# Prefix scan in three regions of 256 tokens, and ScalarE reading x and delta out of PSUM, in a macaron FFN / Mamba / FFN layer on eight cores

## The chip, the cores and the metric

The kernel runs on the 8 cores of one Trainium2 chip. Each core gets one chunk of 256 tokens of its own and up to 768 tokens before it (1024 in all, zero padded at the front), and there is no traffic between cores. The metric is the device time in microseconds of the slowest core. PE is the matmul engine (TensorE), DVE is VectorE, ACT is ScalarE, POOL is GpSimd, SP issues the DMAs.

## The reference

```
x = x + 0.5 * ffn(layernorm(x))
x = x + mamba(layernorm(x))
x = x + 0.5 * ffn(layernorm(x))

ffn(x):    top-2 gate over 8 experts, out = sum_e cw[e] * (gelu(x @ W1[e] + b1[e]) @ W2[e] + b2[e]), then layernorm, gamma, beta
mamba(h):  x, z = split(h @ in_proj)                    # 256 inner channels, 128 model channels
           u = silu(conv4(x) + conv_b)
           dt_low, B, C = split(u @ x_proj)             # 64, 16, 16
           dt = softplus(dt_low @ dt_proj + dt_bias)
           h_t = exp(dt_t * A) * h_(t-1) + dt_t * B_t * u_t      # 16 states a channel, A = -exp(A_log)
           y_t = sum_n h_t * C_t + D * u_t ;  return (y * silu(z)) @ out_proj
```

All is float32; 2 sequences of 1024 tokens, 128 channels.

## The kernel before

**Tiles and passes.** The 8 token tiles of 128 are worked in six FFN passes. Passes 0 to 3 are the first FFN over pairs of tiles (0,1), (2,3), (4,5), (6,7); passes 4 and 5 are the second FFN over the core's own tiles 6 and 7. A step `w1 f e m` is a quarter of expert e's first matmul in pass f (in passes 0 to 3 three matmuls, since each operand is split in a high and a low part), ACT's `w1 f e m` is the gelu of it, and `w2 f e` the second matmul (16 matmuls in passes 0 to 3), which `gate f e` on DVE adds to the sum. PE has `WB = 4` PSUM banks (`work`) for w1 and w2 in turn: a step waits until the fourth step before it has been read, by a gelu (w1) or by a gate (w2).

**The Mamba part.** It works in units u = 0 to 3 of 256 tokens, which follow passes 0 to 3: `out_norm`, `out_apply` (FFN's layernorm and addition, with an rstd on POOL), `m_norm`, `m_apply` (layernorm, with another rstd on POOL), `m_turn` (transpose), `m_split`, `in_x` (24 matmuls: in_proj and the convolution in one), `silu`, `x_proj`, `low` (copies dt_low, B and C out of PSUM, SP then stores them and loads B and C back, spread over all partitions, `load_b`, `load_c`), `dt_proj`, `dt_read`, `sp_tanh`, `sp_exp`, `ratio`, `squares`, `softplus`. The last gives dt and `dtu` = dt*u. All matmuls of a unit share one PSUM bank, `p_mix`, each waiting until the one before has been read.

**The prefix.** Tokens before the own chunk matter only by the state they leave. For them nothing is scanned: `suffix r` makes the sum of dt over the tokens that come after each token of a region (`after`), `drive r i` is dtu*B for some states (128x1024 elements, on DVE or POOL), the ACT step `fold r j` writes exp(A * after) into one of the two banks `p_y`, and the DVE step `fold r j` multiplies it with the drive and sums it over the tokens, into `part`. ACT may be two folds ahead of DVE. There are two regions, `REGIONS = ((0, 1), (2,))`: region 0 is units 0 and 1 (512 tokens; 32 folds of one 512-wide instruction), region 1 is unit 2 (256 tokens; 16 folds of two 256-wide ones). `fade` and `join` bring region 0's state through region 1. Region 0's suffix, drives and folds wait for unit 1's dtu.

**The own chunk** (unit 3, halves k = 0, 1): `drive 2 q`, `drive 3 q` (q a quarter of the states), ACT's `decay k q` (8 exps), `scan k q`, `carry q`, `seen k q` (times C), PE's `ysum k q` (sums over the states by identity matmuls), `y_gate k`, `out_proj k`, `m_add k`, then the second FFN of that tile.

**Order.** The order of the steps on each engine is written out by hand in `PROGRAM`, one list an engine, and every engine runs its list strictly in order; semaphores do the rest. In short, ACT's list before, around unit 2:

```
w1 3 5 1, fold 0 9, fold 0 10, silu 2, fold 0 11 .. fold 0 15, dt_read 2, fold 0 16, fold 0 17, sp_tanh 2,
fold 0 18, sp_exp 2, fold 0 19, w1 3 5 2, w1 3 5 3, w1 3 6 0, squares 2, w1 3 6 1 .. w1 3 7 3, fold 0 20 ..
```

ACT's exp and gelu need different tables; each change from one to the other is an ACT_TABLE_LOAD row.

Of the kernel before, what the change touches and what calls it, by code (L numbers as in the profile page):

```python
# [65 lines left out]
0, w1 3 7 1, w1 3 7 2, w1 3 7 3, w2 3 5, w2 3 6, w2 3 7, m_turn 3, in_x 3, x_proj 3, dt_proj 3, in_z, ysum 0 0, ysum
0 1, ysum 0 2, ysum 0 3, out_proj 0, ysum 1 0, turn_x 4, w1 4 0 0, w1 4 0 1, w1 4 0 2, logits 2, w1 4 0 3, w1 4 1 0,
w1 4 1 1, w1 4 1 2, w1 4 1 3, ysum 1 1, w1 4 2 0, w1 4 2 1, w1 4 2 2, w1 4 2 3, ysum 1 2, w1 4 3 0, w1 4 3 1, w1 4 3
2, w1 4 3 3, w1 4 4 0, w1 4 4 1, w2 4 0, ysum 1 3, turn_cw 4, w1 4 4 2, w1 4 4 3, out_proj 1, base 4, w2 4 1, w1 4 5
0, w1 4 5 1, w2 4 2, w2 4 3, w1 4 5 2, w1 4 5 3, turn_x 5, w1 4 6 0, w1 4 6 1, w1 4 6 2, w2 4 4, logits 3, w1 5 0 0,  # L70
# [13 lines left out]
sp_tanh 0, sp_exp 0, w1 1 6 3, w1 1 7 0, w1 1 7 1, w1 1 7 2, w1 1 7 3, turn_cw 2, w1 2 0 1, w1 2 0 2, w1 2 0 3,
squares 0, base 2, w1 2 1 0, w1 2 1 1, w1 2 1 2, w1 2 1 3, w1 2 2 0, w1 2 2 1, w1 2 2 2, m_turn 1, w1 2 2 3, w1 2 3
0, silu 1, w1 2 3 1, w1 2 3 2, w1 2 3 3, a_setup, turn_cw 3, dt_read 1, sp_tanh 1, sp_exp 1, w1 2 4 0, squares 1, w1
2 4 1, w1 2 4 2, w1 2 4 3, w1 2 5 0, w1 3 0 0, w1 2 5 1, w1 2 5 2, w1 2 5 3, w1 2 6 0, w1 3 0 1, w1 2 6 1, w1 2 6 2,
# [1249 lines left out]
```

## Time and profile before

| | us |
|---|---|
| median of 3 runs (lowest, highest) | 274.88 (274.65, 275.62) |
| the profiled execution's own time | 275.54 |
| span of the profiled core, core 0, the slowest | 272.9 |
| spans of all cores | 264.8 to 272.9 |
| PE busy, matmuls (share of the span) | 203.9 (75%) |
| DVE busy | 182.3 (67%) |
| ACT busy | 180.3 (66%) |
| POOL busy | 73.3 (27%) |

Busy shares are means over stages with different limits, so they bound nothing by themselves; the page's 40 slices show PE full from 14 to 100 us, nearly idle from 156 to 213 us, and full again after that.

### The profile page before, as it was taken

Reading aid. Unit: us, or ns where it says so; the run is one execution under the profiler, and the core shown is the slowest. Engines: PE = TensorE matmul, PEld = TensorE weight load, DVE = VectorE, ACT = ScalarE, POOL = GpSimd, SP = SyncE. Lnnn points to the kernel's source line nnn. Section 1 sums busy time; section 2 is a strip of 40 time slices with the busy share of each in tenths; the row PEclk is TensorE's granted clock in tenths of the full one; section 3 lists DMA queues with packets and bytes.
Section 4 is the critical chain, followed back from the end, with each engine's and each line's share of the span. In section 5 each row is a group of like instructions: output and inputs, shape, how many; then the busy total and the mean of one; then the engine's idle time right before and its main releaser. Section 6 shows DMA issues by size and latency. Waiting matters only on the chain.

```text
span 272.9 us, 4481 instructions; the slowest of 8 cores (264.8 to 272.9 us)
## 1 busy us (share of the span) xinstructions
PE 203.9 (75%) x1457; PEld 187.4 (69%) x1457; DVE 182.3 (67%) x493; ACT 180.3 (66%) x417; POOL 73.3 (27%) x68
## 2 busy tenths in 40 slices
...
GB/s 129 213 247 263 29 4 0 2 0 7 0 2 1 5 214 174 106 50 77 0 104 58 2 154 2 1 33 290 66 59 173 0 0 1 2 0 2 10 1 10
DMA packets 11794, 17.00 MB, mean 62 GB/s; under 512 B 1806, under 2 KB 7932, under 8 KB 11772
## 3 DMA queue, kind: packets, MB, share of 16 engines
...
## 4 chain that ended last, share of the span: by engine, by line
PE 36%; DVE 25%; issue 15%; ACT 12%; POOL 7%; DMA 2%; SPq 1%; DVEq 0%; POOLq 0%; ACTq 0%
PE work L1200 10%; POOL drive L467 5%; PE p_y L1265 4%; PE work L1183 4%; PE work L1117 3%; DVE drive L922 3%; ACT hid L1002 3%; ACT p_y L1073 3%; PE work L1119 3%; PE work L1118 3%; DVE drive L467 3%; DMA w1f<-in_L_ffn_W 2%; DVE drive L892 2%; DVE acc L756 2%; PE p_mix L1247 2%
## 5 line engine op out<-in xcount | busy, mean ns | idle before, releaser
L1002 ACT ACTIVATE hid<-work,cols 128x256 f32<-128x256 f32 (+1 forms) x192 | 70.5, 440 | 35.2 <-PE work L1119 23.2
L1200 PE MATMUL work<-w,hid 128*128 128x128 f32 x640 | 78.0, 276 | 0.0
L1200 PEld LDWEIGHTS work<-w,hid 128*128 128x128 f32 x640 | 74.4, 192 | 0.6 <-issue 0.3
L467 POOL TENSOR_TENSOR drive<-dtu,bc 128x1024 f32<-128x1024 f32 x17 | 42.6, 2532 | 45.7 <-issue 22.4
L1117 PE MATMUL work<-x_hi,w_hi 128*128 128x256 f32 x128 | 42.0, 328 | 8.3 <-ACT hid L1002 4.7
L1073 ACT ACTIVATE p_y<-after,a_neg 128x512 f32<-128x512 f32 (+1 forms) x64 | 34.7, 576 | 12.0 <-DVE drive L892 11.4
L756 DVE SCALAR_TENSOR_TENSOR acc<-work,cw,acc 128x128 f32<-128x128 f32 x80 | 24.6, 345 | 24.0 <-PE work L1200 23.1
L1119 PE MATMUL work<-x_hi,w_lo 128*128 128x256 f32 x128 | 37.5, 293 | 0.0
L1118 PE MATMUL work<-x_lo,w_hi 128*128 128x256 f32 x128 | 37.5, 293 | 0.0
L892 DVE SCALAR_TENSOR_TENSOR drive<-p_y,drive 128x512 f32<-128x512 f32 (+1 forms) x64 | 33.2, 550 | 4.8 <-ACT p_y L1073 4.6
L1117 PEld LDWEIGHTS work<-x_hi,w_hi 128*128 128x128 f32 x128 | 25.8, 201 | 11.8 <-ACT hid L1002 5.3
L1118 PEld LDWEIGHTS work<-x_lo,w_hi 128*128 128x128 f32 x128 | 25.8, 202 | 0.0
L1119 PEld LDWEIGHTS work<-x_hi,w_lo 128*128 128x128 f32 x128 | 25.6, 200 | 0.0
L1265 PE MATMUL p_y<-drive,ident 128*128 128x256 f32 x64 | 17.8, 437 | 7.0 <-DVE drive L477 7.0
L1088 ACT ACTIVATE decay<-dt_own,a_neg 128x128 f32<-128x128 f32 x64 | 19.0, 389 | 4.5 <-DVE drive L922 4.5
L1265 PEld LDWEIGHTS p_y<-drive,ident 128*128 128x128 f32 x64 | 13.8, 222 | 10.4 <-DVE drive L477 8.1
L1183 PE MATMUL work<-x_own,w1f 128*128 128x128 f32 x128 | 18.6, 285 | 1.1 <-ACT x_own L974 0.5
L588 POOL TENSOR_SCALAR o_rs<-o_mv 128x2 f32<-128x2 f32 (+1 forms) x6 | 1.9, 324 | 61.6 <-DVE o_mv L636 61.4
L922 DVE TENSOR_TENSOR_SCAN drive<-decay,drive 128x1032 f32<-128x1032 f32 x8 | 18.1, 2294 | 0.0
L1183 PEld LDWEIGHTS work<-x_own,w1f 128*128 128x128 f32 x128 | 16.6, 190 | 2.0 <-issue 0.6
L1262 PE MATMUL p_y<-dtu,ident 128*128 128x256 f32 x4 | 1.8, 540 | 21.0 <-ACT dtu L1096 21.0
L588 POOL TENSOR_SCALAR f_rs<-f_mv 128x1 f32<-128x1 f32 (+2 forms) x4 | 0.9, 233 | 60.6 <-DVE f_mv L636 60.6
...
## 6 DMA issues: line engine op xcount, KB each, us to landing
...
```

The lines of the kernel that those rows point to most:

```text
L467: return ops.tensor_tensor(dst, x, b, ALU.mult)
L756: v.scalar_tensor_tensor(total, bank(("w2", f, e))[:, j * D:j * D + D], cw[:, cw_of(f) + j, e:e + 1], total, ALU.mult, ALU.add).then_inc(g ...
L892: last = v.scalar_tensor_tensor(x, bank_[:, at:at + n], 1.0, x, ALU.mult, ALU.mult, accum_out=part[:, r, state_, h:h + 1])
L922: v.tensor_tensor_scan(x, decay_run(k, q), x, 0.0, ALU.mult, ALU.add).then_inc(scanned, 1)
L1002: s.activation(hid_part(f, e, m), bank(("w1", f, e, m))[:, 0:P * PASSES[f][1]], ACT.Gelu, bias=b1_col[:, e * M + m:e * M + m + 1]).then_in ...
L1073: last = s.activation(p_y[at % 2][:, first:first + n], after[r][:, h, 1:n + 1], ACT.Exp, scale=a_neg[:, h, state_:state_ + 1])
L1117: t_.matmul(dst, hi_w, hi_x, start=first, stop=False)
L1118: t_.matmul(dst, hi_w, lo_x, start=False, stop=False)
L1119: return t_.matmul(dst, lo_w, hi_x, start=False, stop=last)
L1183: t_.matmul(bank(step)[:, 0:P], w1f[:, e, cut], x_own[:, f % 2, :], start=True, stop=True).then_inc(work_full, 1)
L1200: last = t_.matmul(bank(step)[:, j * D:j * D + D], hid_part(f, e, m)[:, j * P:j * P + P], w2[:, e, m, :], start=m == 0, stop=m == M - 1)
L1265: last = t_.matmul(p_y[k][:, 0:H * P], ident[:, :], lanes(drive_run(k, q))[:, n, :, 1:P + 1], start=False, stop=q == QUARTERS - 1 and n == 3)
```

## The change

Three things are changed together, and the written order of all engines with them.

1. The prefix has three regions of 256 tokens, one a unit. Every fold is two 256-wide instructions on ACT and on DVE, 48 folds in all; `fade` and `join` are done twice. The own chunk's drives are now `drive 3 q` and `drive 4 q`.
2. `silu u`: ACT writes tanh(x/2) as before and then, by Identity with bias, x itself into `u_sb`; DVE makes u in one instruction, (tanh + 1) * x, on SBUF operands. u is twice its old value, which halved constants make up for (`halve` on POOL, `half_d`, and 0.5 in the last step of softplus).
3. `dt_read u`: the relu of delta moves from DVE to ACT.

The core of the diff:

```diff
-REGIONS = ((0, 1), (2,))
 def silu(u):                                   # DVE
     dve.wait_ge(x_tanh, u + 1)
-    v.tensor_scalar(tanh_x[:, :, :], tanh_x[:, :, :], 0.5, 0.5, ALU.mult, ALU.add).then_inc(x_sigmoid, 1)
...
-    for h in range(H):
-        last = v.scalar_tensor_tensor(u_sb[:, h, :], p_mix[:, h * W:h * W + W], convb_col[:, h:h + 1],
-                                      tanh_x[:, h, :], ALU.add, ALU.mult)
+    v.scalar_tensor_tensor(u_sb[:, :, :], tanh_x[:, :, :], 1.0, u_sb[:, :, :], ALU.add,
+                           ALU.mult).then_inc(u_made, 1)
-def relu_dt(u):                                # DVE
-    for h in range(H):
-        last = v.tensor_scalar(dt_of(u)[:, h, :], p_mix[:, h * W:h * W + W], dtb_col[:, h:h + 1], 0.0,
-                               ALU.add, ALU.max)
 def silu(u):                                   # ACT
+    for h in range(H):
+        last = s.activation(u_sb[:, h, :], p_mix[:, h * W:h * W + W], ACT.Identity, bias=convb_col[:, h:h + 1])
 def read_dt(u):                                # ACT, after the two Abs
+    for h in range(H):
+        last = s.activation(dt_of(u)[:, h, :], p_mix[:, h * W:h * W + W], ACT.Relu, bias=dtb_col[:, h:h + 1])
 def fold_decay(r, j):                          # ACT
-    for h in ((j % H,) if whole_bank else range(H)):
+    for h in range(H):
+        last = s.activation(p_y[at % 2][:, h * W:h * W + W], after[r][:, h, 1:W + 1], ACT.Exp,
+                            scale=a_neg[:, h, j:j + 1])
```

The new lists, cut to the parts that the prediction speaks of:

```
ACT: .. w1 1 5 3, a_setup, dt_read 0, sp_tanh 0, sp_exp 0, w1 1 6 0, squares 0, .. w1 2 1 3, fold 0 0 .. fold 0 5,
     w1 2 2 0 .. w1 2 5 1, fold 0 6, fold 0 7, silu 1, fold 0 8 .. fold 0 12, dt_read 1, sp_tanh 1, fold 0 13, sp_exp 1,
     fold 0 14, squares 1, w1 3 0 0 .. w1 2 7 3, fold 0 15, fold 1 0, base 3, fold 1 1, fold 1 2, fade 1, fold 1 3,
     fold 1 4, w1 3 1 0 .. w1 3 4 0, m_turn 2, fold 1 5 .. fold 1 7, silu 2, fold 1 8 .. fold 1 12, dt_read 2, sp_tanh 2,
     sp_exp 2, fold 1 13, squares 2, w1 3 4 1 .. w1 3 7 3, fold 1 14, fold 1 15, fold 2 0 .. fold 2 6, m_turn 3, fold 2 7,
     fold 2 8, silu 3, fold 2 9 .. fold 2 11, dt_read 3, sp_tanh 3, sp_exp 3, fold 2 12, squares 3, fade 2, scale_u,
     fold 2 13, fold 2 14, z_silu, fold 2 15, decay 0 0 ..
PE:  .. w1 2 1 3, w2 1 6, w2 1 7, w2 2 0, w1 2 2 0, w2 2 1, .. w1 2 5 1, in_x 1, w2 2 2, x_proj 1, dt_proj 1, w2 2 3,
     base 3, w2 2 4, w1 3 0 0 .. w1 2 7 3, w2 2 5, w2 2 6, w2 2 7, w1 3 1 0, w2 3 0, w1 3 1 1 .. w1 3 4 0, m_turn 2,
     in_x 2, w2 3 1, x_proj 2, dt_proj 2, w2 3 2, w2 3 3, w1 3 4 1 .. w1 3 7 3, w2 3 4 .. w2 3 7, m_turn 3, ..
DVE: .. gate 1 5, softplus 0, drive 0 0, suffix 0, drive 0 1, drive 0 2, gate 1 6, fold 0 0, fold 0 1, gate 1 7, ..
     .. gate 3 3, softplus 2, fold 1 13, suffix 2, fade 2, drive 2 1, drive 2 0, drive 2 3, gate 3 4, fold 1 14, fold 1 15,
     gate 3 5, fold 2 0, fold 2 1, gate 3 6, fold 2 2, fold 2 3, gate 3 7, out_norm 3, out_apply 3, m_norm 3, fold 2 4,
     m_apply 3, m_split 3, fold 2 5, fold 2 6, drive 2 4, fold 2 7, fold 2 8, silu 3, join 1, fold 2 9, low 3, fold 2 10,
     drive 2 7, fold 2 11, ratio 3, fold 2 12, softplus 3, fold 2 13, fold 2 14, z_silu, fold 2 15, drive 3 3, join 2,
     drive 4 3, drive 3 0, drive 3 1, drive 4 0, scan 0 0, drive 3 2, carry 0, scan 0 1, scan 0 2, scan 0 3, ..
POOL: .. drive 0 3, drive 0 6, .. drive 1 4, drive 1 7, .. drive 2 6, drive 2 5, drive 2 2, out_norm 3, m_norm 3, drive 4 1, ..
```

POOL makes 8 of the 32 drives instead of 22, DVE 24 instead of 10.

## Rows read from the trace of the kernel before

**Rows 1.** Windows of core 0: stretch, length, busy PE, PEld, DVE, ACT, POOL, granted clock.

```profile
60.00:151.00 91.00, 80.36 (x634) 74.88 (x633) 62.24 (x150) 73.34 (x146) 26.62 (x17) 1.00 0.19 60
100.00:156.00 56.00, 46.02 (x365) 42.75 (x363) 48.64 (x109) 49.09 (x92) 29.57 (x15) 1.00 0.24 85
...
156.00:158.00 2.00, 0.00 (x0) 0.00 (x0) 1.97 (x11) 1.56 (x3) 2.00 (x2) 1.00 0.14 25
158.00:160.00 2.00, 0.00 (x0) 0.00 (x0) 1.69 (x6) 1.39 (x3) 1.92 (x3) 0.62 0.94 236
```

**Rows 2.** Timeline of PE: start, length, in unit 2 and at the end of pass 3.

```profile
131.22 0.35 PE L1117 MATMUL p_mix<-xm_s,wx_hi 128*128 128x256 f32 x1
...
134.13 1.95 PE L1200 MATMUL work<-w,hid 128*128 128x128 f32 x16
136.79 1.07 PE L1247 MATMUL p_mix<-u_sb,xp_sb 128*96 128x256 f32 x4 [0.72 <-DVE u_sb L811]
...
150.05 5.53 PE L1200 MATMUL work<-w,hid 128*128 128x128 f32 x48
```

**Rows 3.** Timeline of DVE from gate 3 7 to the first y_gate.

```profile
156.07 0.61 DVE L756 SCALAR_TENSOR_TENSOR acc<-work,cw,acc 128x128 f32<-128x128 f32 x2
...
166.50 0.42 DVE L800 TENSOR_TENSOR xm_s<-p_mix,xm_s 128x256 fp32r<-128x256 f32 x1 [1.06 <-ACT xm_s L1014]
...
173.32 2.31 DVE L805 TENSOR_SCALAR tanh_x<-tanh_x 128x512 f32<-128x512 f32 x1 [2.80 <-ACT tanh_x L1022]
175.77 0.88 DVE L811 SCALAR_TENSOR_TENSOR u_sb<-p_mix,cols,tanh_x 128x256 f32<-128x256 f32 x2
...
188.94 0.69 DVE L868 TENSOR_TENSOR dtu_own<-dt_own,u_sb 128x512 f32<-128x512 f32 x1
...
203.60 6.70 DVE L922 TENSOR_TENSOR_SCAN drive<-decay,drive 128x1032 f32<-128x1032 f32 x3
...
212.87 4.63 DVE L477 TENSOR_TENSOR drive<-drive,bc 128x1024 f32<-128x1024 f32 x4
...
224.22 0.42 DVE L933 SCALAR_TENSOR_TENSOR zs<-p_y,zs 128x256 f32<-128x256 f32 x1 [2.30 <-PE p_y L1265]
```

**Rows 4.** Timelines of ACT and DVE: folds, reads, gelus, a table load.

```profile
107.28 1.30 ACT L1073 ACTIVATE p_y<-after,a_neg 128x512 f32<-128x512 f32 x2
...
131.81 1.28 ACT L1073 ACT_TABLE_LOAD   x1
...
139.68 0.82 ACT L1036 ACTIVATE sp_r<-p_mix,cols 128x256 f32<-128x256 f32 x2
...
145.36 1.20 ACT L1002 ACTIVATE hid<-work,cols 128x256 f32<-128x256 f32 x3
...
187.59 1.66 ACT L1073 ACTIVATE p_y<-after,a_neg 128x256 f32<-128x256 f32 x4
...
176.57 0.41 DVE L892 SCALAR_TENSOR_TENSOR drive<-p_y,drive 128x256 f32<-128x256 f32 x1
...
177.94 0.08 DVE L892 DVE_READ_ACCUMULATOR drive<-p_y,drive 128x1 f32 x1
```

**Rows 5.** Groups by line and shape: count, busy, mean ns of one, idle before.

```profile
L467 POOL TENSOR_TENSOR drive<-dtu_own,bc 128x1024 f32<-128x1024 f32 x5 | 12.6, 2545 | 9.5 <-DVE dtu_own L868 9.5
...
L467 DVE TENSOR_TENSOR drive<-dtu_own,bc 128x1024 f32<-128x1024 f32 x3 | 3.8, 1261 | 0.0
```

**Rows 6.** Timelines of POOL and DVE: a DVE step beside a POOL drive.

```profile
162.62 2.34 POOL L467 TENSOR_TENSOR drive<-dtu,bc 128x1024 f32<-128x1024 f32 x1
...
162.74 2.56 DVE L789 TENSOR_SCALAR xm<-xs,m_mv,m_rs 128x128 f32<-128x128 f32 x2 [0.61 <-issue]
...
199.99 2.33 DVE L910 TENSOR_TENSOR faded<-faded,part 128x32 f32<-128x32 f32 x1
```

**Rows 7.** Timeline of DVE, the steps from gate 0 7 to m_split 0.

```profile
47.91 1.12 DVE L756 SCALAR_TENSOR_TENSOR acc<-work,cw,acc 128x128 f32<-128x128 f32 x4
...
55.54 0.42 DVE L800 TENSOR_TENSOR xm_s<-p_mix,xm_s 128x256 fp32r<-128x256 f32 x1
```

More of the change, by code:

```diff
@@ L66 @@
[L66 to L70, printed above, removed]
@@ L84 @@
[L84 to L87, printed above, removed]
-w1 3 0 2, fold 0 0, fold 0 1, w1 3 0 3, w1 3 1 0, w1 2 6 3, w1 3 1 1, w1 2 7 0, w1 3 1 2, w1 2 7 1, w1 3 1 3, w1 2 7
@@ L115 @@
-0 20, fold 0 21, gate 3 6, fold 0 22, fold 0 23, gate 3 7, fold 0 24, out_norm 3, fold 0 25, fold 0 26, out_apply 3,
-m_norm 3, fold 0 27, m_apply 3, m_split 3, fold 0 28, fold 0 29, suffix 1, fold 0 30, fold 0 31, silu 3, fold 1 0,
-fold 1 1, low 3, fold 1 2, fade, fold 1 3, dt_read 3, ratio 3, fold 1 4, fold 1 5, softplus 3, fold 1 6, z_silu,
-fold 1 7, fold 1 8, fold 1 9, fold 1 10, fold 1 11, fold 1 12, fold 1 13, fold 1 14, fold 1 15, drive 2 3, join,
-drive 3 2, scan 0 1, scan 0 2, scan 0 3, carry 2, scan 0 0, carry 3, carry 0, carry 1, seen 0 0, seen 0 1, seen 0 2,
@@ new lines @@
+0, w1 3 7 1, w1 3 7 2, w1 3 7 3, fold 1 14, fold 1 15, fold 2 0, fold 2 1, fold 2 2, fold 2 3, fold 2 4, fold 2 5,
+fold 2 6, m_turn 3, fold 2 7, fold 2 8, silu 3, fold 2 9, fold 2 10, fold 2 11, dt_read 3, sp_tanh 3, sp_exp 3, fold
+2 12, squares 3, fade 2, scale_u, fold 2 13, fold 2 14, z_silu, fold 2 15, decay 0 0, decay 0 2, decay 0 1, decay 0
+3, decay 1 1, decay 1 2, decay 1 0, decay 1 3, turn_x 4, w1 4 0 0, w1 4 0 1, w1 4 0 2, w1 4 0 3, w1 4 1 0, w1 4 1 1,
+w1 4 1 2, w1 4 1 3, w1 4 2 0, w1 4 2 1, w1 4 2 2, w1 4 2 3, w1 4 3 0, w1 4 3 1, w1 4 3 2, w1 4 3 3, route_top 2, w1
@@ new lines @@
+pre_norm 0, pre_apply 0, columns, turn_x 0, split 0, route_top 0, split 1, split 2, split 3, route_rest 0, split 4,
+pre_norm 1, gate 0 0, pre_apply 1, gate 0 1, gate 0 2, split 5, gate 0 3, turn_x 1, mix_setup, split 6, gate 0 4,
+halves, split 7, turn_x 2, gate 0 5, turn_x 3, route_top 1, route_rest 1, gate 0 6, gate 0 7, out_norm 0, out_apply
+0, m_norm 0, gate 1 0, m_apply 0, m_split 0, gate 1 1, gate 1 2, silu 0, low 0, gate 1 3, ratio 0, gate 1 4, gate 1
+5, softplus 0, drive 0 0, suffix 0, drive 0 1, drive 0 2, gate 1 6, fold 0 0, fold 0 1, gate 1 7, fold 0 2, fold 0
@@ new lines @@
+3, out_norm 1, gate 2 0, fold 0 4, gate 2 1, out_apply 1, m_norm 1, fold 0 5, m_apply 1, m_split 1, drive 0 7, drive
+0 5, fold 0 6, drive 0 4, fold 0 7, silu 1, fold 0 8, fold 0 9, low 1, fold 0 10, fold 0 11, fold 0 12, gate 2 2,
+gate 2 3, ratio 1, fold 0 13, fold 0 14, gate 2 4, softplus 1, drive 1 0, suffix 1, drive 1 2, fade 1, drive 1 1,
+gate 2 5, fold 0 15, fold 1 0, gate 2 6, fold 1 1, fold 1 2, gate 2 7, out_norm 2, fold 1 3, gate 3 0, out_apply 2,
+m_norm 2, fold 1 4, m_apply 2, m_split 2, drive 1 3, fold 1 5, fold 1 6, drive 1 5, fold 1 7, silu 2, fold 1 8, fold
```

378 lines of the change are left out of this document (170 added, 208 removed).

## The prediction, made before the change was run

> **What bounds the kernel now.** I read the windows first, then the timelines of PE, ACT and DVE around each change of the bounding engine, and the chain of waits to check them. PE is the bound of passes 0 to 3 at first, but between 100 and 156 us it is busy for only 46.0 of 56.0 us [rows 1]: it stands still while ACT, in the middle of a run of exps, doesn't empty its PSUM banks. Its last matmul of pass 3 ends at 150.05 + 5.53 = 155.6 us [rows 2]. Then PE is all but idle. What counts there is a serial chain and the DVE work beside it: gate 3 7 ends at 156.7, m_split 3 at 166.9, u of unit 3 is made at 176.65, its dtu at 189.6, the first scan starts at 203.6, the first `seen` at 212.9, and the first y_gate at 224.2 [rows 3]. From there to the end 48.7 us of the second FFN follow, of which the change touches little. So the question has two halves: when does gate 3 7 end, and how long is it from there to y_gate 0 (now 67.5 us)?
>
> **First half: ACT before gate 3 7.** Ahead of the last gelu of pass 3, ACT had 20 folds of 0.65 us (13.0), and gets 30 of 2 x 0.415 = 0.83 us (24.9), more by 11.9. Three units also get the Identity and the Relu reads, each pair priced like the two Abs reads, 0.82: 3 x 1.64 = 4.9 [rows 4]. These operations aren't in the trace; a bound from above is the 1.30 of two 512-wide exps, from below the 0.82 of two Abs, which they are nearest to, as same size and source. Together ACT gets 16.8 us more ahead of that gelu. From 60 to 151 us it was idle for 91.0 - 73.3 = 17.7 us [rows 1]. So the room is just there, if every hole could be filled, and holes that come from waiting for PE can't.
>
> The new list has four runs of exps before the last gelus; a load of the table at either end is 1.28 [rows 4]. What PE can do meanwhile: w2 is 5.53 / 3 = 1.84, in_x 134.13 - 131.22 = 2.9, x_proj 1.07 and dt_proj I take as the same [rows 2], and a w1 about as long as its gelu, 0.4 [rows 4].
> Run 1 (fold 0 0 to 0 5): ACT 6 x 0.83 + 2.56 = 7.5; PE has four w2 and a w1, 7.8. But DVE must first do drive 0 0, suffix 0, two more drives and a gate, 5.6 us, with two POOL drives beside it; ACT may only be two folds ahead. Stall 2 to 5.
> Run 2 (fold 0 6 to 0 14 with silu 1, dt_read 1, sp_tanh 1, sp_exp 1, squares 1): 7.5 + 1.6 + 1.6 + 0.7 + 0.6 + 2.1 + 2.6 = 16.7; PE has in_x, three w2, two small ones and four w1: 2.9 + 5.5 + 2.1 + 1.6 = 12.1. Stall 4.6.
> Run 3 (six folds): 8.2 and four w2 with three w1, 8.6. Stall 0 to 2, since DVE comes late again.
> Run 4 (nine folds, unit 2) is run 2 once more: 4.6.
> That is 11 to 16 us, 14 in the middle, and some 2 us of small waits, in place of the 55.6 - 46.0 = 9.6 us of now [rows 1]: PE ends pass 3 at about 162.
>
> **Then DVE is late too.** dtu 2 comes 11 us before PE's end: after squares 2 there follow a table load, fifteen w1 at ACT's pace and four w2, 14.6 less the 1 us by which PE runs ahead, and dtu 2 is 2.5 us after squares. From dtu 2 to gate 3 7 DVE's list has seven folds of 0.69 (two pitches of 0.345, [rows 4]), suffix 1.3, fade 0.4, three drives of 1.26 [rows 5] and four gates of 0.6 [rows 3]: 4.8 + 1.3 + 0.4 + 3.8 + 2.4 = 12.7. Beside it POOL makes drives 2 6, 2 5 and 2 2, 2.35 us each when undisturbed. A POOL drive holds up DVE steps whose operands all lie in SBUF: m_apply 3 took 2.56 us beside one that ran from 162.62 to 164.96, and a product of 32 columns took 2.33 [rows 6]. Bounds: nothing, if the three pairs happen not to meet; 7.0, if each DVE drive waits for a whole POOL drive. I take two of three, 4.7. Gate 3 7 then ends at 162 - 11 + 12.7 + 4.7, some 168.5: 11.8 later than now.
> By the Trainium skill (SBUF — State Buffer, SBUF: two separate sides) VectorE and GpSimd share one port pair under an exclusive lock, and whichever starts first keeps it for its whole instruction. The two rows above look just like that; read strictly, DVE and POOL would alternate here, three waits of 2.35, and the sum below would be 2.3 us more.
>
> **Second half: gate 3 7 to y_gate 0.** Gate to m_split: 10.2 us now (156.7 to 166.9), with folds and POOL drives in the way; unit 0, without them, took 55.96 - 49.03 = 6.9 [rows 7]. The new list has no POOL drive there, and its one fold waits in the shadow of POOL's rstd: -3.3. in_x 3 stays 5.5 us, at half clock: the clock fell (mean 0.62) in the second pair of microseconds after PE went idle [rows 1], and the new gap is longer than that too. ACT and DVE until u: 4.2 now (172.45 to 176.65), of which 1.9 is tanh_x held up by a POOL drive (2.31 instead of 0.43); new 0.82 + 0.82 on ACT and one DVE instruction of 0.7, with 0.1 between, 2.5: -1.7. Undisturbed, this step would be 0.25 us longer than before, not shorter. u to dtu, 13.0 us: the relu puts 0.8 ahead of sp_tanh, and one fold in place of two ahead of squares takes 0.8 off: 0. Hidden by nothing; without that luck +0.8. dtu to the first scan: 14.0 us now, for ten folds, a drive on DVE and a held-up join; new three folds, z_silu, five drives, join: 2.1 + 0.7 + 6.2 + 0.4 = 9.4: -4.6. The loads of B for the own drives go out 2 us after `low 3`, ten us before they are wanted, so they cost nothing. Scan to y_gate: 20.6 us, plus drive 3 2 in the middle of the scans: +1.2. Together -8.4.
>
> **The second FFN.** Same steps, a little shuffled; between y_gate 0 and 1 DVE has four seen, two scans and one drive in both. I take 0, within 1.5 either way. The start (columns ahead of turn_x 0) is within 0.3.
>
> **Sum.** +11.8 - 8.4 = +3.4 us. The profiled execution took 275.54 (its span 272.9, 2.6 around it), 0.66 over the median; so 274.88 + 3.4 = 278.3.
>
> **Rivals.** Half a per cent, about what a measurement of this kernel tells from no change, is 1.4 us: 273.5 to 276.3. Gate 3 7 breaks even at 156.7 + 8.4 = 165.1.
> (a) The sum above, gate 3 7 between 165 and 171: 275 to 281, chance 0.42. For it: ACT's 16.8 us against 17.7 of idle time; against it: the four runs lie where PE has two to four w2 ready.
> (b) The early folds fill holes that nobody wanted. DVE is busy for 62 of 91 us from 60 to 151 [rows 1], so it can take them; POOL has 8 drives instead of 22, and if they don't meet DVE's drives, gate 3 7 ends at 163.9; if also the runs stall PE no more than now, it is bound by four w2 after the last gelu, 151 + 7.4, so 158.4 to 159. That gives 278.3 - 4.7 = 273.6 and, at the end, 274.88 + 2 - 8.4 = 268.5. The mechanism is one: region 0 starts at unit 0's dtu, some 28 us earlier than now, and takes seven to eight us of folds out of the tail; it decides once gate 3 7 ends before 165.1. Chance 0.35.
> (c) ACT is the bound throughout, and a gap in PE's work inside a run lasts the 2 to 4 us after which the clock fell at 158 us; then the next w1s run at half clock and the runs grow. Each such fall costs about 2.5 us (in_x took 5.5 against 2.9). Two of them and full POOL waits: 278.3 + 5 + 2.3 = 285.6. Chance 0.13.
> (d) Both halves cancel within the 1.4 us: 274.9. Chance 0.10.
> Faster by over 0.5% is most of (b): with its upper edge taken off and the low edge of (a) added, 0.34. Same: (d) and edges, 0.16. Slower 0.50. The likeliest case's own range is 275 to 281; the range for 8 in 10 reaches down to 268.5, the end of (b), and up to 284, below the end of (c).
>
> **What would show it.** In the changed profile: gate 3 7 (the pair of DVE gates behind PE's last 128-wide matmuls of pass 3) ends near 168.5; PE idle for 16 us or more between 60 and its end of pass 3; POOL's drives in the 150s with DVE drives of 2 to 3.6 us beside them. From gate 3 7: m_split after 6.9, u after 14.9, dtu after 27.9, scan after 37.2, y_gate after 59.1 us. ACT's Identity and Relu 0.41 each. I am wrong if PE ends pass 3 before 160 (runs are covered), if DVE's drives stay at 1.2 us beside POOL, or if the tail is not shortened, because ACT's fold 2 15 or the decays come later than DVE wants them.

## The result, and the profile after

The changed kernel takes 279.05 us in the median of 20 runs, the kernel before 275.45 beside it. The ratio is 1.0083, 95% interval 1.0054 to 1.0113, so it is slower, by some 2.3 us. (Executions in which a whole die ran slower are in the medians but not in the ratio, which is why the medians lie further apart.) The profiled execution took 276.59 us, span 274.1 on core 4.

Windows of core 4 of the changed kernel, columns as in [rows 1]: stretch, length, busy PE, PEld, DVE, ACT, POOL, granted clock.

```profile
60.00:151.00 91.00, 75.86 (x551) 69.66 (x549) 72.21 (x219) 81.57 (x178) 14.52 (x12) 0.94 0.23 65
...
88.00:94.00 6.00, 5.19 (x31) 5.04 (x32) 3.54 (x17) 5.17 (x13) 0.94 (x2) 0.72 0.00 0
102.00:108.00 6.00, 5.16 (x24) 4.23 (x24) 3.90 (x21) 5.86 (x15) 0.00 (x0) 0.72 0.20 58
126.00:132.00 6.00, 4.49 (x25) 4.49 (x26) 4.38 (x21) 4.97 (x11) 1.87 (x4) 0.72 0.00 0
150.00:156.00 6.00, 5.11 (x30) 5.11 (x31) 5.90 (x11) 5.34 (x14) 2.62 (x2) 0.72 0.43 175
```

ACT was idle for 17.7 of these 91 us before and is idle for 9.4 now, and PE does less in them: 75.9 us of busy time instead of 80.4 [rows 1], at a lower clock. The four short stretches lie each at the end of one of the four runs of exps. In each the granted clock fell for a few microseconds to its lower level (mean 0.72). Core 0 of the kernel before has 1.00 up to the end of pass 3 and falls only at 158 us [rows 1]; on its cores 4, 5 and 7 the clock falls once inside the passes (mean 0.79 from 108 to 116 us), on the other five not at all.

Timeline of DVE on the same core, from dtu 2 to the first y_gate: start, length, step (rows left out are mostly folds).

```profile
150.81 0.75 DVE L825 SCALAR_TENSOR_TENSOR dtu<-after,half_keep,u_sb 128x512 f32<-128x512 f32 x1
...
152.16 1.27 DVE L835 TENSOR_TENSOR_SCAN after<-one,after 128x256 f32<-128x256 f32 x2
153.47 2.35 DVE L855 TENSOR_TENSOR faded<-a_neg,after 128x32 f32<-128x32 f32 x1
155.74 7.92 DVE L441 TENSOR_TENSOR drive<-dtu,bc 128x1024 f32<-128x1024 f32 x3
163.59 0.59 DVE L730 SCALAR_TENSOR_TENSOR acc<-work,cw,acc 128x128 f32<-128x128 f32 x2
...
169.27 0.60 DVE L730 SCALAR_TENSOR_TENSOR acc<-work,cw,acc 128x128 f32<-128x128 f32 x2
...
176.46 0.42 DVE L774 TENSOR_TENSOR xm_s<-p_mix,xm_s 128x256 fp32r<-128x256 f32 x1 [1.06 <-ACT xm_s L970]
...
184.04 0.69 DVE L779 SCALAR_TENSOR_TENSOR u_sb<-tanh_x,u_sb 128x512 f32<-128x512 f32 x1 [3.28 <-ACT u_sb L983]
...
196.10 0.69 DVE L828 SCALAR_TENSOR_TENSOR dtu_own<-dt_own,u_sb 128x512 f32<-128x512 f32 x1
...
205.38 2.30 DVE L878 TENSOR_TENSOR_SCAN drive<-decay,drive 128x1032 f32<-128x1032 f32 x1
...
225.45 0.43 DVE L889 SCALAR_TENSOR_TENSOR zs<-p_y,zs 128x256 f32<-128x256 f32 x1 [0.80 <-PE p_y L1218]
```

Beside it the last 64 matmuls of pass 3, from PE's timeline of the same core:

```profile
156.42 7.31 PE L1153 MATMUL work<-w,hid 128*128 128x128 f32 x64
```

And POOL's timeline, its drives at the start of region 0 and those of region 2:

```profile
75.05 5.96 POOL L441 TENSOR_TENSOR drive<-dtu,bc 128x1024 f32<-128x1024 f32 x2 [25.74 <-issue]
...
153.38 8.06 POOL L441 TENSOR_TENSOR drive<-dtu,bc 128x1024 f32<-128x1024 f32 x3 [23.19 <-DMA bc<-bc_scratch]
```

DVE's two drives beside the first of these rows:

```profile
75.47 6.62 DVE L441 TENSOR_TENSOR drive<-dtu,bc 128x1024 f32<-128x1024 f32 x2
```

| | predicted | changed kernel, core 4 |
|---|---|---|
| PE ends pass 3 | 162 | 163.7 |
| held up by POOL between dtu 2 and gate 3 7 | 4.7 | 6.5 |
| gate 3 7 ends | 168.5 | 169.9 |
| from there to m_split done | 6.9 | 7.0 |
| to u | 14.9 | 14.9 |
| to dtu | 27.9 | 26.9 |
| to the first scan | 37.2 | 35.5 |
| to y_gate 0 | 59.1 | 55.6 |

(169.27 + 0.60 = 169.87 is the zero of the lower rows. The 6.5 us are 2.35 - 0.19 for `fade` and 7.92 - 3.6 for three drives of which one takes 1.2 when nothing is beside it.) Gate 3 7 comes 13.2 us later than before, the stretch to y_gate is 12.0 shorter (67.5 before, [rows 3]), and 48.65 us follow, 48.7 before.

One core isn't the whole of it. In this same execution gate 3 7 starts at 162.35 us on core 7 and at 169.27 on core 4, and PE ends pass 3 between 159.4 and 164.3 us over the eight cores. The slowest core is what is timed. Here is what sets the two cores apart, DVE and POOL of core 7:

```profile
150.96 0.19 DVE L855 TENSOR_TENSOR faded<-a_neg,after 128x32 f32<-128x32 f32 x1
151.06 5.67 DVE L441 TENSOR_TENSOR drive<-dtu,bc 128x1024 f32<-128x1024 f32 x3
...
162.35 0.60 DVE L730 SCALAR_TENSOR_TENSOR acc<-work,cw,acc 128x128 f32<-128x128 f32 x2
...
152.66 8.67 POOL L441 TENSOR_TENSOR drive<-dtu,bc 128x1024 f32<-128x1024 f32 x3 [23.50 <-DMA bc<-bc_scratch]
```

On core 4 POOL's first drive started just ahead of `fade` and three DVE steps were held up: `fade` and the first two drives. On core 7 it started 1.7 us behind `fade` and one was, the last drive (5.67 us for three, 3.5 with nothing beside them). `fade` itself started 2.5 us later on core 4; the rest of the 6.9 us between the two is this. Over the eight cores three steps were held up on cores 0, 4 and 5, two on cores 2, 3 and 6, one on cores 1 and 7, and the three cores with three have the three latest gates 3 7 (166.35 to 169.27 us; the next is core 3 with 166.19). The clock doesn't sort them so. Windows of core 3, then of core 7:

```profile
60.00:159.00 99.00, 87.53 (x648) 81.71 (x647) 80.90 (x228) 89.36 (x197) 23.52 (x15) 0.93 0.25 66
60.00:159.00 99.00, 83.85 (x636) 78.06 (x636) 83.02 (x242) 91.09 (x201) 20.83 (x15) 0.97 0.22 66
```

The mean clock of that stretch is 0.93 on core 3, where PE ends pass 3 first of all (159.4), 0.93 on core 1, where it ends last (164.3), and 0.97 on core 7.

### The profile page after: what moved, and what is told of

Read it like the earlier page. It is cut to its first block and busy times, and to the rows that moved or that the text cites. A ratio compares the mean times of both kernels' runs of the same rounds, so it can differ in the third digit from the quotient of the medians.

```text
span 274.1 us, 4589 instructions; the slowest of 8 cores (267.7 to 274.1 us)
## 1 busy us (share of the span) xinstructions
PE 207.4 (76%) x1457; PEld 190.9 (70%) x1457; DVE 195.9 (71%) x561; ACT 192.3 (70%) x466; POOL 40.6 (15%) x57
## 5 line engine op out<-in xcount | busy, mean ns | idle before, releaser
L1026 ACT ACTIVATE p_y<-after,a_neg 128x256 f32<-128x256 f32 x96 | 40.5, 467 | 17.3 <-DVE drive L846 16.5
L1071 PE MATMUL work<-x_lo,w_hi 128*128 128x256 f32 x128 | 39.0, 305 | 0.0
L846 DVE SCALAR_TENSOR_TENSOR drive<-p_y,drive 128x256 f32<-128x256 f32 x96 | 35.7, 417 | 1.3 <-ACT p_y L1026 1.1
L1070 PEld LDWEIGHTS work<-x_hi,w_hi 128*128 128x128 f32 x128 | 27.3, 213 | 11.4 <-ACT hid L958 7.1
L441 POOL TENSOR_TENSOR drive<-dtu,bc 128x1024 f32<-128x1024 f32 x7 | 18.8, 2709 | 77.3 <-DMA bc<-bc_scratch 47.3
L441 DVE TENSOR_TENSOR drive<-dtu,bc 128x1024 f32<-128x1024 f32 x17 | 29.1, 1728 | 0.1
L1218 PE MATMUL p_y<-drive,ident 128*128 128x256 f32 x64 | 16.4, 410 | 16.1 <-DVE drive L451 16.1
L1071 PEld LDWEIGHTS work<-x_lo,w_hi 128*128 128x128 f32 x128 | 27.6, 215 | 0.0
L1072 PEld LDWEIGHTS work<-x_hi,w_lo 128*128 128x128 f32 x128 | 27.4, 214 | 0.0
L1218 PEld LDWEIGHTS p_y<-drive,ident 128*128 128x128 f32 x64 | 12.8, 206 | 19.1 <-DVE drive L451 17.2
L958 ACT ACT_TABLE_LOAD x10 | 12.8, 1283 | 0.2
L1070 PE MATMUL p_mix<-xm_s,wx_hi 128*128 128x256 f32 x32 | 10.4, 326 | 2.7 <-DVE xm_s L774 2.7
```

What stands on the lines that cost most here:

```text
L441: return ops.tensor_tensor(dst, x, b, ALU.mult)
L846: last = v.scalar_tensor_tensor(x, bank_[:, h * W:h * W + W], 1.0, x, ALU.mult, ALU.mult, accum_out=part[:, r, j, h:h + 1])
L958: s.activation(hid_part(f, e, m), bank(("w1", f, e, m))[:, 0:P * PASSES[f][1]], ACT.Gelu, bias=b1_col[:, e * M + m:e * M + m + 1]).then_in ...
L1026: last = s.activation(p_y[at % 2][:, h * W:h * W + W], after[r][:, h, 1:W + 1], ACT.Exp, scale=a_neg[:, h, j:j + 1])
L1070: t_.matmul(dst, hi_w, hi_x, start=first, stop=False)
L1071: t_.matmul(dst, hi_w, lo_x, start=False, stop=False)
```

## The experiments

Ratios are to the kernel before, with 95% intervals, timed beside it. The changed kernel's is 1.0083.

| | ratio | interval |
|---|---|---|
| e1 reads alone, on the kernel before | 1.0061 | 1.0043 to 1.0080 |
| e2 three regions alone | 1.0102 | 1.0069 to 1.0134 |
| e3 region 2's POOL drives to DVE | 0.9982 | 0.9943 to 1.0020 |
| e4 half of the exps left out | 0.9821 | 0.9780 to 0.9862 |
| e5 PE kept busy in the runs | 0.9954 | 0.9921 to 0.9987 |
| e6 all prefix drives to DVE | 0.9831 | 0.9803 to 0.9860 |
| e7 kernel before, one POOL drive later | 0.9891 | 0.9854 to 0.9928 |
| e8 e6 with PE kept busy in the runs | 0.9817 | 0.9800 to 0.9833 |
| e9 e8 with PE busy in the tail too | 0.9861 | 0.9836 to 0.9887 |
| e10 e6 with the reads on DVE | 0.9983 | 0.9951 to 1.0016 |
| e11 e9, cut to the gaps | 0.9665 | 0.9633 to 0.9697 |
| e12 e11, two folds later | 0.9656 | 0.9633 to 0.9680 |

**e1, the reads alone.** In the kernel before:

```diff
 def silu(u):                                   # ACT
+    for h in range(H):
+        last = s.activation(u_sb[:, h, :], p_mix[...], ACT.Identity, scale=0.5, bias=half_b[:, h:h + 1])
-DVE: .. dt_read 0, .. dt_read 3, ..            # relu; u in one instruction, (tanh + 1) * x/2
+ACT: .. dt_read u, relu u, ..
```

> The kernel before (two regions, old lists) with the reads alone: ACT makes tanh, then Identity with scale 0.5, and Relu; DVE makes u in one instruction and no relu. By the prediction's prices ACT gets 1.64 us in each unit, and what of it lies in a run of exps stalls PE: 1.6 for unit 2, 0 to 1.6 for unit 1, and in the tail u is not later (one held-up DVE step replaces another) but dtu is 0.8 later, since sp_tanh waits for the Relu. Together 2 to 3 us more, ratio to before 1.007 to 1.011. Rival: DVE, freed of 1.5 us a unit, is the one that is late, and PE only sees shorter waits: ratio 0.994 to 1.002. If the three regions are the whole loss, this kernel is at 1.000.

1.0061, 1.7 us: just under the lower edge, away from the rival. The reads cost in the old order a little less than their time on ACT says.

**e2, the three regions alone.** The changed kernel with DVE's old `silu` and relu, `dt_read u` ahead of `ratio u`.

> The changed kernel with x and delta read by DVE again, so three regions and the new lists alone. If the two parts add up as priced, this kernel loses only what the changed one loses less the reads' share: 2.3 - 1.6 - 0.8 = about 0, ratio to before 0.998 to 1.004. Rival: gate 3 7 is set by DVE's list, which gets 0.85 (relu) and 0.6 (silu) more ahead of dtu 2 and again in the tail, so the reads on ACT were a gain inside this order: ratio 1.009 to 1.014.

1.0102: the rival's side, and the two parts don't add up (0.6% and 1.0% alone, 0.8% together). Only two executions stand behind this number, and its interval overlaps that of the changed kernel. So what the reads on ACT are worth inside the new order can't be told from it. The profiled execution, 282.09 us, is 4 us longer than those two, so its rows don't explain it either.

**e3, region 2's drives by DVE.**

```diff
-POOL: .. m_norm 2, drive 2 6, drive 2 5, drive 2 2, out_norm 3, ..
+POOL: .. m_norm 2, out_norm 3, ..
+DVE:  .. gate 3 7, .., m_norm 3, drive 2 2, fold 2 4, .. fold 2 8, drive 2 5, silu 3, .. drive 2 6, ratio 3, ..
```

> The changed kernel with POOL's three drives of region 2 (2 6, 2 5, 2 2) made by DVE, each behind gate 3 7 just ahead of the fold that wants it. If the port lock (fade 2.35 for 0.4, three DVE drives in 7.9 for 3.6: 6.5 us lost ahead of gate 3 7) sets gate 3 7, DVE's drives beside nothing take 1.2 each, gate 3 7 comes right behind PE's last matmul, some 5.5 us earlier than the changed kernel's 169.9, that is near 164.5, and the three drives cost 0 to 2 us in the tail: 3.5 to 5.5 us less than the changed kernel, ratio to before 0.989 to 0.996. Rival: gate 3 7 is set by ACT's runs of exps alone, the DVE drives were only waiting anyway; then gate 3 7 stays near 169 and the three drives add up to 3.7 us: ratio 1.008 to 1.021.

0.9982, 1.0% below the changed kernel: a gain, but less than the 3.5 to 5.5 us that the theory said. Timeline of DVE on core 0, to be held against the rows from 153.47 on above:

```profile
153.75 0.19 DVE L855 TENSOR_TENSOR faded<-a_neg,after 128x32 f32<-128x32 f32 x1
153.86 3.49 DVE L441 TENSOR_TENSOR drive<-dtu,bc 128x1024 f32<-128x1024 f32 x3
158.71 0.61 DVE L730 SCALAR_TENSOR_TENSOR acc<-work,cw,acc 128x128 f32<-128x128 f32 x2 [1.35 <-PE work L1153]
...
164.95 0.61 DVE L730 SCALAR_TENSOR_TENSOR acc<-work,cw,acc 128x128 f32<-128x128 f32 x2
```

The same instructions take 0.19 and 3.49 us instead of 2.35 and 7.92. DVE is early now (gate 3 4 waits 1.35 us for PE), so of the 6.6 us by these rows only 4.3 arrive at gate 3 7, and 3.4 at y_gate, since drive 2 2 stands ahead of m_apply 3. `fade` and the drives take 0.19 and 3.5 us on all eight cores, gate 3 7 starts between 161.9 and 165.0 us (162.4 to 169.3 in the changed kernel), and the spans lie between 268.3 and 271.1 us (267.7 to 274.1). PE still ends pass 3 as late as before the edit, between 160.8 and 164.0 us. So what this edit takes away ahead of gate 3 7 is the hold-up alone.

**e4, half of the exps.**

```diff
 def fold_decay(r, j):                          # ACT
-    for h in range(H):
+    for h in range(H if r == 2 or at < 2 else 1):
```

> The changed kernel, but ACT makes only one of the two exps (the first channel half) in each fold of regions 0 and 1 behind the first two, so the state of the second half is not the reference's; DVE's instructions are all there. Ahead of the last gelu of pass 3 this takes 0.42 us from each of 30 folds, 12.6 us of ACT. If the runs of exps on ACT stall PE, PE ends pass 3 at 153 to 158 instead of 163.7, dtu 2 comes earlier by as much, and the time falls by 5 to 10 us: ratio to before 0.972 to 0.990. Rival: the runs are paced by DVE (drives and folds, 0.69 a fold, and the port lock), ACT just waits longer inside them: PE's end moves by less than 3 us, ratio 0.997 or more.

0.9821, 2.6% or 7.2 us below the changed kernel for 12.6 us taken off ACT (28 of the 30 halved folds, 11.8 us, lie ahead of the last gelu). PE's last matmuls of pass 3, on core 4, to be held against 156.42 above:

```profile
148.48 7.31 PE L1153 MATMUL work<-w,hid 128*128 128x128 f32 x64
```

That is 7.9 us earlier. Not every core moves so far: over cores 4 to 7 PE ends pass 3 between 155.8 and 160.3 us, in the changed kernel between 160.9 and 163.7. ACT's runs do pace PE, but not alone: on core 4 ACT waits 11 us for DVE's folds between 60 and 155 us, in the changed kernel 5.6.

**e5, PE kept busy.**

```diff
+def warm(k, n):                                # PE; p_pre is free there
+    for _ in range(n):
+        t_.matmul(p_pre[:, 0:W], w1f[:, 0, 0:P], w1f[:, 0, 0:W], start=True, stop=True)
-PE: .. w1 2 2 0, w2 2 1, w1 2 2 1, w1 2 2 2, w1 2 2 3, ..
+PE: .. w1 2 2 0, warm 0 4, w2 2 1, w1 2 2 1, warm 1 5, w1 2 2 2, warm 2 3, w1 2 2 3, ..      # and in 8 more places
```

> The changed kernel with 40 unneeded matmuls (128x256, some 0.27 us each) put where PE waits longest in the four runs of exps: before w2 2 1, w1 2 2 2, w1 2 2 3 (run 1), x_proj 1, dt_proj 1 (run 2), w1 3 1 2, w1 3 1 3 (run 3), in_x 2, x_proj 2, dt_proj 2, w1 3 4 2 (run 4). Nothing else is changed. In the changed kernel the granted clock fell to 0.50 for some 3.5 us after each run (90 to 93, 104 to 107, 128 to 131, 151 to 155 us on core 4), in the kernel before never until 156. Theory of the clock (the mechanism of the prediction's rival c): each fall costs about 1.7 us of matmul work that PE then lacks; with PE busy the clock stays at 1.00 up to PE's end of pass 3, which comes 2 to 5 us earlier on the slowest core, and the cores spread less: ratio to before 0.994 to 1.002. Rival: PE is behind ACT and DVE there anyway, and the matmuls only come on top: ratio 1.008 to 1.015.

0.9954: with 40 matmuls more, whose results nobody reads, the kernel is 1.3% faster than the changed one and even than the kernel before. Windows of core 0:

```profile
88.00:94.00 6.00, 6.00 (x43) 5.44 (x42) 5.21 (x25) 5.97 (x15) 1.87 (x4) 1.00 0.00 0
102.00:108.00 6.00, 6.00 (x39) 4.91 (x38) 4.37 (x21) 5.83 (x14) 0.00 (x0) 1.00 0.34 79
126.00:132.00 6.00, 6.00 (x45) 5.74 (x45) 4.32 (x21) 5.36 (x14) 1.81 (x4) 1.00 0.00 0
150.00:156.00 6.00, 6.00 (x54) 6.00 (x53) 5.97 (x9) 5.98 (x15) 3.76 (x2) 1.00 0.25 100
```

The clock is 1.00 in all four stretches, and 1.00 from 60 to 159 us on all eight cores. PE ends pass 3 between 158.3 and 161.5 us over the cores, in the changed kernel between 159.4 and 164.3. The hold-up by POOL is untouched: on core 0, where it again meets three DVE steps, gate 3 7 starts at 168.26 us, on the other seven between 164.2 and 165.1.

**e6, no POOL drive in the prefix.** e3's edit, and

```diff
-POOL: .. m_norm 0, drive 0 3, drive 0 6, out_norm 1, m_norm 1, drive 1 4, drive 1 7, out_norm 2, ..
+POOL: .. m_norm 0, out_norm 1, m_norm 1, out_norm 2, ..
+DVE:  .. fold 0 3, drive 0 2, fold 0 4, .. m_split 1, drive 0 3, drive 0 7, .. drive 0 6, fold 0 12, ..
+      .. drive 1 4, fold 1 8, .. drive 1 7, drive 1 6, ..
```

> The changed kernel with all seven prefix drives of POOL made by DVE: 2 2, 2 5, 2 6 as in the run before this, and also 0 3, 0 6, 1 4, 1 7, each behind m_split or between folds in the shade of ACT, and drive 0 2 behind the first folds. So no DVE step meets a POOL drive before the own chunk. Run 1 loses its 4.2 us of held-up DVE drives and the scan of unit 1 its 2.1. Theory of the port lock: DVE makes the first fold of region 0 near 79 instead of 82.5, PE's waits in run 1 (4.4 us) shrink to under 2, and the time falls below that of the kernel with only region 2's drives moved: ratio to before 0.985 to 0.995. Rival: the four more drives (4.9 us of DVE between 95 and 140) make DVE late in runs 2 and 4: ratio 0.998 to 1.008.

0.9831, better than the lower edge: 2.5% below the changed kernel, with DVE doing seven drives more. ACT's first run, from table load to table load, on core 0:

```profile
76.62 1.28 ACT L1025 ACT_TABLE_LOAD   x1
...
83.40 1.28 ACT L957 ACT_TABLE_LOAD   x1
```

and in the changed kernel, on core 4:

```profile
76.36 1.28 ACT L1026 ACT_TABLE_LOAD   x1
...
83.41 1.67 ACT L1026 ACTIVATE p_y<-after,a_neg 128x256 f32<-128x256 f32 x4 [4.08 <-DVE drive L846]
...
86.99 1.28 ACT L958 ACT_TABLE_LOAD   x1
```

The run is 6.8 us long instead of 10.6, and the 4.08 us of waiting for DVE are gone. Of the 5.4 us that DVE's two drives shrink by there (6.62 to one of 1.2), 4.2 are the hold-up; 1.2 are drive 0 2, which this edit also moves behind the first folds. PE ends pass 3 between 158.4 and 160.3 us.

**e7, the kernel before, one POOL drive moved.**

```diff
-POOL: .. m_norm 3, drive 1 5, drive 1 7, drive 1 4, drive 1 2, drive 1 6, drive 2 0, ..
+POOL: .. m_norm 3, drive 1 7, drive 1 2, drive 1 4, drive 1 5, drive 1 6, drive 2 0, ..
```

> The kernel before with one edit in POOL's list: drive 1 5, which ran beside m_apply 3 at 162.62, goes behind drive 1 7, which waits for the end of region 0 (170.5 us), and the list there becomes 1 7, 1 2, 1 4, 1 5, 1 6. By the prediction's reading of the tail m_apply 3 takes 0.6 instead of 2.56 us and everything behind it is 2.0 us earlier; tanh_x 3 and join are held up as before, so the ratio to before is 0.991 to 0.995. Rival: m_apply's stall is no loss, since what follows waits for something else, or the drive that is now later (POOL until 182.6 instead of 180.2) holds up DVE's softplus steps or folds 1 4 and 1 10: ratio 0.998 to 1.004.

0.9891, 3.0 us, more than the 2.0 expected. Timeline of DVE on core 1, to be held against [rows 3] and [rows 6]:

```profile
162.44 0.60 DVE L788 TENSOR_SCALAR xm<-xs,m_mv,m_rs 128x128 f32<-128x128 f32 x2 [0.61 <-issue]
...
170.27 0.82 DVE L804 TENSOR_SCALAR tanh_x<-tanh_x 128x512 f32<-128x512 f32 x1 [2.00 <-ACT tanh_x L1021]
...
179.22 1.60 DVE L835 SCALAR_TENSOR_TENSOR sp_r<-sp_b,sp_r 128x512 f32<-128x512 f32 x1 [0.54 <-ACT sp_r L1050]
...
195.64 2.33 DVE L909 TENSOR_TENSOR faded<-faded,part 128x32 f32<-128x32 f32 x1
```

m_apply 3 takes 0.60 instead of 2.56. tanh_x met the end of a POOL drive and lost 0.4 instead of 1.9, `ratio 3` (sp_r) lost 0.9 that it didn't lose before, join 2.1 as before: together 1.96 + 1.5 - 0.9 = 2.6 us. The way there is less simple than this sum. Held against the same core 1 before, in_x 3 takes 4.6 us instead of 5.5, as the clock rises inside it, and dtu comes 28.9 us behind gate 3 7 instead of 33.0; but then y_gate waits 2.4 us for PE instead of 1.0, and comes after 63.6 instead of 66.3. One reordering in a list of an engine that is off the path, and no instruction less.

**e8, e6 with PE kept busy in the runs** (36 matmuls, as e5).

> The kernel of e6 (all prefix drives on DVE) and 36 unneeded matmuls (128x256) in PE's waits of the four runs, as in e5 but placed by e6's own gaps. In e6 the granted clock is still 0.70 to 0.95 in 90 to 110 us and 0.84 in 140 to 150 us. Theory of the clock: it stays at 1.00 up to the end of pass 3 and e6 gains once more, but less than the 1.3% that e5 gained on the changed kernel, as e6 has fewer falls (two or three a core instead of four): 0.5 to 2.5 us, ratio to before 0.974 to 0.981. Rival: in e6 ACT alone paces the runs, the falls are hidden behind it: ratio 0.982 to 0.986.

0.9817 against 0.9831, no difference that can be told: the rival. The added matmuls did lift the clock (from 60 to 159 us 0.98 on six cores and 1.00 on two, in e6 0.93 to 0.98), and PE's end of pass 3 did not move: 158.7 to 160.5 us, in e6 158.4 to 160.3. So in this order a fall of the clock is hidden behind something else, ACT by the rival. That e5 gained because PE was short of time in its longer runs fits both, but no run shows it by itself.

**e9 and e11, PE kept busy in the tail.** On e8:

```diff
-PE: .. w2 3 7, m_turn 3, in_x 3, x_proj 3, dt_proj 3, in_z, ysum 0 0, ..
+PE: .. w2 3 7, warm 26, m_turn 3, warm 3, in_x 3, warm 7, x_proj 3, warm 2, dt_proj 3, in_z, warm 14, ysum 0 0, ..    # e9
+PE: .. w2 3 7, warm 16, m_turn 3, warm 2, in_x 3, warm 4, x_proj 3, warm 1, dt_proj 3, in_z, warm 8, ysum 0 0, ..     # e11
```

> The kernel of e8 and 52 more unneeded matmuls in the stretch between pass 3 and the second FFN: 26 ahead of m_turn 3, 3 ahead of in_x 3, 7 ahead of x_proj 3, 2 ahead of dt_proj 3, and 14 ahead of ysum 0 0, which start when the second scan is done. The prediction took in_x 3 to cost 5.5 us at half clock and 2.9 at full. If the clock stays up, in_x 3 takes 2.9, x_proj and dt_proj 1.1 each instead of 2.0 and 1.2, and the ysums keep up with DVE's seen, so that y_gate 0 waits 0 to 1 instead of 2.3 us: together 3 to 5.5 us less than e8, ratio to before 0.955 to 0.970. Rival: what follows waits for ACT and DVE in any case, or the added matmuls come ahead of m_turn 3 and hold it up: within 1 us of e8.

0.9861, slower than e8: outside both expectations. The size of a matmul was wrong: 0.27 us is x_proj's 1.07 by its four records [rows 2], but each such matmul leaves two records. Timeline of PE on core 2 of e9:

```profile
160.21 11.39 PE L1236 MATMUL p_pre<-w1f 128*128 128x256 f32 x52
171.43 0.38 PE L1171 MATMUL p_mix<-ident,xm 128*128 128x128 f32 x2
...
204.47 8.93 PE L1236 MATMUL p_pre<-w1f 128*128 128x256 f32 x28 [20.00 <-DVE drive L879]
213.23 0.59 PE L1216 MATMUL p_y<-dtu,ident 128*128 128x256 f32 x2
```

11.39 / 26 = 0.44 us each, so m_turn 3 had to wait for the added work (m_split 3 is done 10.8 us behind gate 3 7, in e8 7.9), and ysum 0 0 too (y_gate waited 2.91 us). With the numbers cut:

> As e9, with the unneeded matmuls cut to the gaps. In e9 one took 0.44 us at full clock, not 0.27: the 26 ahead of m_turn 3 took 11.4 us and held it up by 3 us, the 14 ahead of ysum 0 0 took 8.9 and made y_gate 0 wait 2.9 us, while in_x 3 ran at full clock. Now 16, 2, 4, 1 and 8 in the five places. Theory: the matmuls no longer hold anything up (m_turn 3 at 6.9 us behind gate 3 7), in_x 3 takes 2.9 instead of 5.5 us, and y_gate 0 waits under 1.5: 2 to 4 us less than e8, ratio to before 0.967 to 0.975. Rival: DVE, which has drives and folds to do in that time, is the one that sets dtu 3, so a faster in_x gives back less than 1 us: ratio 0.978 to 0.984.

0.9665, 1.5% below e8, at the lower edge. Timeline of DVE on core 4 of e11:

```profile
160.73 0.60 DVE L731 SCALAR_TENSOR_TENSOR acc<-work,cw,acc 128x128 f32<-128x128 f32 x2
...
173.91 0.68 DVE L780 SCALAR_TENSOR_TENSOR u_sb<-tanh_x,u_sb 128x512 f32<-128x512 f32 x1
...
184.82 0.69 DVE L829 SCALAR_TENSOR_TENSOR dtu_own<-dt_own,u_sb 128x512 f32<-128x512 f32 x1
...
213.90 0.42 DVE L890 SCALAR_TENSOR_TENSOR zs<-p_y,zs 128x256 f32<-128x256 f32 x1 [0.52 <-PE p_y L1219]
```

From the end of gate 3 7 (161.33) u takes 13.3 us, dtu 24.2 and y_gate 52.6. On core 6 of e8, where gate 3 7 is done at 161.60, they took 15.5, 27.9 and 57.9; in the changed kernel 14.9, 26.9 and 55.6.

**e10, e6 with the reads on DVE.**

```diff
-DVE: .. ratio 0, .. ratio 3, ..                # and e2's silu and relu
+DVE: .. dt_read 0, ratio 0, .. dt_read 3, ratio 3, ..
```

> The kernel of e6 with x and delta read by DVE (the code of e2). It tells what the reads on ACT are worth when no POOL drive is in the way. In the kernel before, moving the reads to ACT cost 0.6%; in the changed kernel putting them back to DVE cost 0.2%, within the interval. If the price on ACT counts (1.64 us a unit inside runs of exps, and sp_tanh behind Relu in the tail: +0.8), this kernel is 1 to 3 us faster than e6: ratio 0.972 to 0.979. Rival: DVE now makes all prefix drives and is the later one; its 1.5 us a unit count as much as ACT's: ratio 0.981 to 0.989.

0.9983, 1.5% above e6: the rival, and more. In this order the reads on ACT are worth 4 us, where in the kernel before they cost 1.7. ACT's run 4 (its table loads) is from 127.93 to 146.84 us on core 2, 18.9 us, and from 128.42 to 145.20 on core 0 of e6, 16.8. Here DVE's silu and relu stand on the chain inside the run: PE's x_proj 1 waits 2.39 us for u, in e6 1.54. The 4 us need not all be the reads' own: the granted clock is lower in e10 too (0.85 to 0.94 over 100 to 162 us, in e6 0.89 to 0.97), and PE ends pass 3 between 161.5 and 165.5 us instead of 158.4 to 160.3. How much of this the clock adds no run shows.

**e12, two folds later.** On e11:

```diff
-DVE: .. fold 2 2, fold 2 3, gate 3 7, out_norm 3, out_apply 3, m_norm 3, drive 2 2, fold 2 4, m_apply 3, ..
+DVE: .. fold 2 2, gate 3 7, out_norm 3, fold 2 3, out_apply 3, m_norm 3, drive 2 2, m_apply 3, fold 2 4, ..
```

> The kernel of e11 with two DVE folds moved: fold 2 3 from ahead of gate 3 7 into the wait for POOL's rstd behind out_norm 3, fold 2 4 from ahead of m_apply 3 to behind it. In e8 gate 3 7 starts 0.95 us behind PE's last matmul and m_apply 3 waits for drive 2 2 and fold 2 4 (7.9 us from gate to m_split, where 6.9 would do). Theory: gate 3 7 and m_split 3 come 0.6 and 0.5 us earlier, 0.5 to 1.2 us less than e11: ratio to before lower than e11's by 0.002 to 0.004. Rival: ACT's folds or the matmuls ahead of m_turn 3 take it back: no difference.

0.9656 against 0.9665: no difference that can be told. Gate 3 7 starts 0.3 us behind PE's last matmul instead of 0.9, but from its end to m_split 3 it is 8.6 us instead of 7.6, so what gate 3 7 gained is lost again before m_split 3. Both are the best kernels of the study, some 9 us faster than the kernel before.

## Why the prediction came out as it did

Forecast 278.3, slower; ratio 1.0083, that is 277.7 beside the 275.45 of the kernel before. The mechanism of rival (a) is what happens. That the size came out so near is partly luck: gate 3 7 came 1.4 us later than forecast and the tail was 3.6 us shorter, and the two errors go against each other.

**Step 1, ACT's runs make PE late: right in kind, 162 forecast, 163.7 read; one term missing.** e4 shows the cause: 12.6 us of exps less, 7.2 us less time. The sum had 16 us of waiting between 60 us and PE's end of pass 3. On core 4 it is 15.1 (10.7 before, on core 0). But the sum counted only waiting. PE's busy time in that stretch is 88.6 us, 84.9 before, as it also worked at the lower clock four times. The prediction had that only as rival (c), with a chance of 0.13 and ACT as the bound throughout. It is part of the likeliest case, not a case beside it: all eight cores of the changed kernel have such falls, and e5 shows that they cost time (-1.3% without them). In this execution they don't pick the slowest core, though; step 2 does.

**Step 2, the hold-up between POOL and DVE: right in kind, under-sized.** 4.7 us forecast, 6.5 read, near the bound of 7.0. e3 takes away just this and gains 1.0%. I had counted two of three meetings; on core 4 all three of POOL's drives held up a DVE step, `fade` and the first two drives, and the third drive ran free. Two of three was the right mean over the eight cores (17 of 24), but the time is that of the slowest, and there a forecast has to take the worst case that one of eight cores is likely to meet. Two smaller terms went the other way: dtu 2 was made 12.2 us ahead of PE's end instead of 11, and DVE's own work from dtu 2 to gate 3 7 was 11.8 us instead of 12.7. With PE's 1.7 us that gives gate 3 7's error: 1.7 + 1.8 - 1.2 - 0.9 = 1.4. VectorE and GpSimd share a port pair under an exclusive lock, says the Trainium skill (SBUF — State Buffer, SBUF: two separate sides). By the strict reading the sum was 280.6. The rows agree with that reading: a product of 32 columns takes 2.35 us beside a POOL drive and 0.19 without one, and on core 4 the three waits are there; on the other cores there are one to three, as POOL's first drive started at another moment against `fade`. What the prediction left out altogether is the first run: POOL's drives 0 3 and 0 6 at 75 us held up DVE's by 4.2 us and the exps with them. "Stall 2 to 5" covered it in size, not in cause; e6 shows that it was worth having away.

**Step 3, the shorter tail: -8.4 forecast, -12.0 read.** m_split came within 0.1 us on all cores, and u on core 4. e7 confirms one of the reasons on the kernel before: the stall of m_apply 3 was real time (2.0 us priced, 3.0 measured with its neighbours). Three terms were off. From dtu to the first scan it took 8.6 us on all eight cores, not 9.4. From u to dtu it took 12.1 us on core 4, not 13.0, x_proj 3 taking 1.28 us where it had taken 1.99; that is the clock, which rose there just then, and on core 7, where x_proj 3 took 2.02, it was 12.8. And from the first scan to y_gate 20.1, not 21.8: I added 1.2 us for drive 3 2 and gave no thought to the wait of y_gate for PE, 2.30 us before [rows 3] and 0.80 now, into which the drive can go. But core 0 before and core 4 now are a lucky pair: over all eight cores this stretch took 19.2 to 20.8 us before (mean 20.0) and 20.1 to 21.6 now (mean 20.8). So some 0.8 of the 1.2 us did arrive on the mean core.

**The sum.** +13.2 - 12.0 = +1.2 in the two profiles (spans 272.9 and 274.1), +3.4 forecast, +2.3 by the timed ratio; the profiled execution is one of the faster ones of this kernel.

**The parts.** The prediction priced the reads at 1.64 us a unit on ACT and gave DVE's relief no value. e1 agrees (+0.6%), e10 doesn't (-1.5% for having them on ACT). So which engine's time counts seems to depend on the order around it, though part of e10's loss may be the clock. How the loss of the changed kernel splits between reads and regions is not settled: the two parts alone give 0.6% and 1.0%, together 0.8%, and e2's number rests on two executions.
